# Two attention layers: other heads for the projections and statistics, gathers and additions in another order, scatters at the end of the iteration

## The edit

In layer zero the query projection moves from heads 4 and 5 to 3 and 4, and the value projection from 12 and 13 to 13 and 14, with their copies; the experts' weights are converted and loaded at other heads; keys are stacked behind the maxima; and both scatters of a unit are issued at the end of the iteration, for unit `u - 3` instead of `u - 4`. In the second layer's prologue the gathers, additions and turns are in another order. In its loop the statistics of unit `u + 4` move from head 8 to head 13, the normalisation from head 13 to head 1 of the next iteration, and the eight additions from heads 0 to 7 to heads 0, 1, 4, 6, 7, 8, 9 and 12. In both layers the first two transposed scores and exponentials are in the prologue. The new function `transposed` holds what stood in the loop.

```diff
@@ -211,7 +211,7 @@
         def load_ctx(sp, n):
             sp.dma_start(cin[:, n % 2], ctx_t(n)).then_inc(ctx_loaded[n % 2], 16)
 
-        XT_AT, Q_AT, K_AT, V_AT = (0, 4, 8, 12) if routing else (9, 12, 1, 5)
+        XT_AT, Q_AT, K_AT, V_AT = (0, 3, 8, 13) if routing else (9, 12, 1, 5)
         MT_AT, WO_AT = 10, 13
         NORM, NORM_AT = 4, 13
         LEAD = H // 2
@@ -252,7 +252,9 @@
             counters["dve"] += [stats2_done, mv2_done, logits_done, best_done, where_done, hot_done, took_done, ranked, prod_done, posf_done, pos_done, acc_done]
             counters["pool"] += [var2_done, rstd2_done, minus_done, shift2_done, xlo2_done]
 
-        HIGH_AT = {2: (0, 0), 3: (0, 2), 5: (1, 0), 6: (1, 2)}
+        HIGH_AT = {4: (0, 0), 5: (0, 2), 8: (1, 0), 9: (1, 2)}
+        ADD_AT = (0, 1, 4, 6, 7, 8, 9, 12)
+        FIRST = 2
         ITERATIONS = range(UNITS + (4 if routing else 2))
 
         def run_units(step):
@@ -404,11 +406,15 @@
                             sp.wait_ge(st_done, c1 + t_at[n - KQ, H - 1] + 1)
                         if routing:
                             stack_queries(n)
-                        stack_keys(n)
+                        else:
+                            stack_keys(n)
                     if live(u + 1):
                         stack_maxima(u + 1)
-                    if not routing and live(n):
-                        stack_queries(n)
+                    if live(n):
+                        if routing:
+                            stack_keys(n)
+                        else:
+                            stack_queries(n)
                     n = u - 2
                     if routing and live(n):
                         sp.wait_ge(xhi2_done, c1 + n + 1)
@@ -502,21 +508,19 @@
                 def first_added():
                     identities()
                     gather(0)
+                    gather(1)
                     column_of_ones()
-                    gather(1, 0, 4)
                     factors(0)
-                    gather(1, 4, 8)
-                    gather(2, 0, 4)
+                    gather(2, 0, 5)
                     factors(1)
-                    gather(2, 4, 8)
-                    gather(3, 0, 5)
+                    gather(2, 5, 8)
+                    gather(3, 0, 6)
                     factors(2)
-                    gather(3, 5, 8)
-                    for n in range(3):
-                        add_output_bias(n)
+                    gather(3, 6, 8)
                     gather(4)
                     factors(3)
-                    add_output_bias(3)
+                    for n in range(4):
+                        add_output_bias(n)
 
                 first_routed() if routing else first_added()
 
@@ -553,24 +557,24 @@
                         if u == 0:
                             pool.wait_ge(clo_done, c1 + n)
                         context_parts(n)
-                    if routing and live(u - 4):
-                        scatter(u - 4, 0)
                     if routing and 2 * u + 1 < EARLY:
-                        for e in (2 * u, 2 * u + 1):
-                            expert_low(e)
+                        expert_low(2 * u)
                     n = u + NORM
                     gather(u + 5, 0, 5)
                     if live(n):
                         factors(n)
                     gather(u + 5, 5, 8)
+                    if routing and 2 * u + 1 < EARLY:
+                        expert_low(2 * u + 1)
                     if live(n):
                         add_output_bias(n)
                     n = u - 2
                     if routing and live(n):
                         pool.wait_ge(xhi2_done, c1 + n + 1)
                         nc.gpsimd.tensor_tensor(xh[:, n % 2, :, 1], xn2[:], xh[:, n % 2, :, 0], ALU.subtract).then_inc(xlo2_done, 1)
-                    if routing and live(u - 4):
-                        scatter(u - 4, 1)
+                    if routing and live(u - 3):
+                        for q in range(QT):
+                            scatter(u - 3, q)
 
                 run_units(step)
                 if unused is not None:
@@ -689,6 +693,9 @@
                     normalize(3)
                     maxima_high(0)
                     query_high(2)
+                    act.wait_ge(table_set, 16)
+                    for k in range(FIRST):
+                        exps(0, k)
 
                 def first_added():
                     context_high(0)
@@ -726,9 +735,7 @@
                     for k in range(H):
                         if routing and k == 13 and live(u - 2):
                             turned(u - 2)
-                        if live(u):
-                            if routing and u == 0 and k == 0:
-                                act.wait_ge(table_set, 16)
+                        if live(u) and not (u == 0 and k < FIRST):
                             exps(u, k)
                         if routing and k == 9 and live(u - 2):
                             norm_again(u - 2)
@@ -755,14 +762,18 @@
                             project_high(u + 3, 2, k_done, ps_b, bk, ks_stacked, kh_done)
                         if k == 11 and live(u):
                             numerators(u, 0)
-                        if k == (15 if adding and u == 0 else NORM_AT) and live(u + NORM):
+                        if routing and k == NORM_AT and live(u + NORM):
                             normalize(u + NORM)
+                        if adding and k == 1 and u > 0 and live(u + 3):
+                            normalize(u + 3)
                         if k == V_AT + 2 and live(u + 3):
                             copy_values(u + 3, ps_b)
-                        if routing and k in (12, 14) and 2 * u + 1 < EARLY:
-                            e = 2 * u + 2 + (k == 14)
-                            act.wait_ge(e_low, 2 * (e - 1))
-                            route.load_expert(act, e, e_loaded[e % 2])
+                        if routing and k == 14 and 2 * u < EARLY:
+                            act.wait_ge(e_low, 2 * (2 * u + 1))
+                            route.load_expert(act, 2 * u + 2, e_loaded[0])
+                        if routing and k == 2 and 1 <= u and 2 * u <= EARLY:
+                            act.wait_ge(e_low, 2 * (2 * u))
+                            route.load_expert(act, 2 * u + 1, e_loaded[1])
                     if feed is not None:
                         if 0 <= u - 5 < FEED_PARTS:
                             feed.split_high(act, u - 5)
@@ -1009,22 +1020,24 @@
                     key_low(1)
                     context_low(3)
                     norm_low_part(0)
+                    add_experts(1)
                     query_low(0)
+                    statistics(1)
                     output_bias()
-                    add_experts(1)
-                    statistics(1)
                     key_low(2)
                     for k in range(H):
                         maximum(0, k)
-                        if k == 10:
+                        if k == 4:
                             norm_low_part(1)
-                        if k == 14:
+                        if k == 9:
                             query_low(1)
-                    maxima_low(0)
-                    add_experts(2)
+                        if k >= 8:
+                            add_expert(2, k - 8)
                     statistics(2)
                     for k in range(LEAD):
                         maximum(1, k)
+                        if k == 1:
+                            maxima_low(0)
                         if k == 6:
                             norm_low_part(2)
                     query_low(2)
@@ -1065,8 +1078,8 @@
                             add_expert(3, 2 * k + 1)
                         if adding and u == 0 and k == 3:
                             statistics(3)
-                        if adding and live(u + 4) and (k - 7 if u == 0 else k) in range(8):
-                            add_expert(u + 4, k - 7 if u == 0 else k)
+                        if adding and live(u + 4) and (k - 7 in range(8) if u == 0 else k in ADD_AT):
+                            add_expert(u + 4, k - 7 if u == 0 else ADD_AT.index(k))
                         if k == 5 and live(u - 1):
                             invert(u - 1, 1)
                             weigh(u - 1, 1)
@@ -1077,7 +1090,7 @@
                             dve.wait_ge(ahi_done, c1 + n + 1)
                             dve.wait_ge(wo_done, c1 + n)
                             nc.vector.tensor_tensor(alo[:], ps_a[:], ahi[:], ALU.subtract).then_inc(alo_done, 1)
-                        if k == (15 if adding and u == 0 else 8) and live(u + NORM):
+                        if k == (8 if routing else 13 if u else 15) and live(u + NORM):
                             statistics(u + NORM)
                         if k == K_AT + 2 and live(u + 3):
                             project_low(u + 3, 3, kh_done, ps_b, bk, ks_stacked, kl_done)
@@ -1179,6 +1192,19 @@
```

(41 more changed lines are left out.)

## The computation

```python
x = x + _L0_xattn_ref(_layernorm(x), ctx_1024, ctx_1024, mask, Wq, bq, Wk, bk, Wv, bv, Wo, bo)   # 16 sequences of 256, 16 heads of 16
x = x + _L0_ffn_ref(_layernorm(x), ...)      # top 4 of 16 experts per token, softmax of their logits as weights
x = x + _L1_xattn_ref(_layernorm(x), ctx_1024, ctx_1024, Wq, bq, Wk, bk, Wv, bv, Wo, bo)         # attends across the batch: 256 groups of 16
x = x + _L1_ffn_ref(_layernorm(x), w_gate, w_up, w_down)   # down(silu(gate(x)) * up(x))

def _L1_xattn_ref(query, key, value, ...):
    scores = jnp.einsum('bhnd,chnd->hnbc', q, k) * scale
    p = jax.nn.softmax(scores, axis=-1)
    out = jnp.einsum('hnbc,chnd->bhnd', p, v)
    return jnp.einsum('bnd,ed->bne', out, Wo) + bo
```

## The kernel as it stood

| | us |
|---|---|
| median of 3 runs | 1423.49 (1423.31 to 1426.23) |
| profiled execution, its own time | 1418.93 |
| its span | 1417.1 |
| PE busy in the span | 1139.3 (80%) |
| DVE busy | 986.6 (70%) |
| ACT busy | 716.6 (51%) |
| POOL busy | 843.7 (60%) |

### Profiler output for the unedited kernel

The page is one execution under the profiler, slowest core; times in us unless marked ns, Lnnn a source line. Parts: engine busy times, 40 slices in busy tenths (PEclk is TensorE's granted clock), DMA queues, the critical chain, the costliest instruction groups (busy, mean ns, idle before and its releaser), DMA issues. The chain is left out here.

```text
span 1417.1 us, 34896 instructions
## 1 busy us (share of the span) xinstructions
PE 1139.3 (80%) x10915; PEld 849.0 (60%) x10916; DVE 986.6 (70%) x2345; ACT 716.6 (51%) x1379; POOL 843.7 (60%) x933
## 2 busy tenths in 40 slices
PE   5788889999882088899999996457888888739997
PEld 3455566666542067779999995334666666515554
DVE  7767777878743189878888887576788887424552
ACT  3467657676661045445555553224556666524442
POOL 4768665656466456677777773667776660015663
PEclk8999999999995589999999999677999999959999
DMA  7444443331210156753433364554565552022221
GB/s 203 105 128 109 120 74 76 84 77 54 54 33 24 26 168 193 93 122 122 120 121 119 122 149 125 131 134 116 168 187 145 135 132 63 27 70 72 89 74 61
DMA packets 139526, 149.66 MB, mean 106 GB/s; under 512 B 39888, under 2 KB 114640, under 8 KB 139352
## 3 DMA queue, kind: packets, MB, share of 16 engines
q1 hardware_dynamic: 112672, 97.51, 24.7%
q0 software_dynamic: 17920, 37.84, 11.4%
q10 hardware_dynamic: 8800, 12.59, 3.0%
HBM read 83.90 MB, written 38.40 MB: 86 GB/s over the span
## 5 line engine op out<-in xcount | busy, mean ns | idle before, releaser
L588 ACT ACTIVATE l_pt<-l_ps_t 128x512 f32<-128x512 f32 (+1 forms) x512 | 244.3, 494 | 221.5 <-PE l_ps_t L1297 216.8
L924 DVE TENSOR_REDUCE l_mx<-l_ps_s 128x2 f32<-128x512 f32 (+1 forms) x512 | 275.9, 549 | 113.1 <-PE l_ps_s L1179 111.7
L1778 PE MATMUL cp_ps_g<-cp_xt,ro_wexp 128*128 128x256 f16 x1920 | 226.9, 276 | 10.4 <-ACT cp_xt L1708 9.4
L1614 POOL DMA_INDIRECT cp_rows<-moe_rows,cp_now x160 | 164.1, 1026 | 72.0 <-DVE cp_now L1667 32.4
L1778 PEld LDWEIGHTS cp_ps_g<-cp_xt,ro_wexp 128*128 x1920 | 185.9, 99 | 35.0 <-issue 12.4
L466 POOL DMA_INDIRECT l_picked<-expert_rows,ah_slots x128 | 134.0, 1047 | 41.8 <-issue 40.2
L536 POOL DMA_INDIRECT row_tokens<-l_token_id,ro_pos x128 | 125.8, 982 | 42.1 <-issue 41.4
L1619 POOL TENSOR_TENSOR cp_a_lo<-cp_act_f,cp_a_hi 128x512 f16<-128x512 f32 x80 | 93.5, 1168 | 64.4 <-ACT cp_a_hi L1747 62.4
L1739 ACT ACTIVATE cp_sg<-cp_gate 128x512 f32<-128x512 f32 x80 | 50.4, 630 | 143.1 <-DVE cp_gate L1673 143.1
L1179 PE MATMUL l_ps_s<-ro_wexp 96*128 96x256 f16 x512 | 101.2, 281 | 15.7 <-DVE l_mx L924 10.3
L1789 PE MATMUL cp_ps_y<-ro_wexp,cp_a_hi 128*128 x640 | 109.6, 273 | 4.5 <-POOL cp_a_lo L1619 2.4
(11 more groups left out here) (270 smaller groups left out, 2786.0 us busy)
## 6 DMA issues: line engine op xcount, KB each, us to landing
expert_rows<-cp_yout SPq DMA_DIRECT2D x80, 256.0 KB
x<-l_yout SPq DMA_DIRECT2D x64, 128.0 KB
ro_wexp<-l_nat SPq DMA_DIRECT2D x96, 64.0 KB
ro_wexp<-l_nat SPq DMA_DIRECT2D x48, 128.0 KB
l_ks<-l_nat SPq DMA_DIRECT2D x96, 64.0 KB
l_qs<-l_nat SPq DMA_DIRECT2D x48, 128.0 KB
ro_raw<-in_gate_up ACTq DMA_DIRECT2D x10, 512.0 KB, 4.3
l_cin<-in_ctxT SPq DMA_DIRECT2D x16, 256.0 KB, 5.4
```

The lines of the kernel that those rows point to most:

```text
L588: nc.scalar.activation(pt[:, h % 8], ps_t[:, at % 2, :, 0:span], ACT.Exp).then_inc(exp_done, 1)
L924: nc.vector.reduce_max(mx[:, n % 2, :, 8 * (k % 2) + k // 2], ps_s[:, at % 2, :, 0:span], AX_X).then_inc(max_done, 1)
L1614: nc.gpsimd.indirect_dma_start(rows[:, n, h], None, route.rows_dram[:, :], bass.IndirectOffsetOnAxis(ap=now[:, n, h:h + 1], axis=0)).then_ ...
L1778: last = nc.tensor.matmul(ps_g[:, b, m], route.wexp[:, bass.ds(e, 1), cols:cols + P].rearrange("p o n -> p (o n)"), xt[:, b, part, c], sta ...
```

## A guess before measuring

The prediction took TensorE to bound layer zero's loop, and layer two's loop to be closed through VectorE. Its terms, -13 - 5 - 5 + 15 = -8 us, gave 1415 us, range 1394 to 1436.

## Measured

The kernel now needs 3.2% more time.

| | before | after |
|---|---|---|
| median, us | 1424.41 (1423.31 to 1426.23, 4 runs) | 1466.31 (1463.51 to 1467.37, 4 runs) |
| ratio | | 1.0317, 95% interval 1.0288 to 1.0347 |
| span of the profiled execution, us | 1417.1 | 1461.7 |
| PE / DVE / POOL busy, us | 1139.3 / 986.6 / 843.7 | 1153.7 / 978.0 / 835.5 |

A forecast was written before the change was run, and what follows sets the result against it.

The forecast's parts named there:

- layer zero's loop would gain 13 us: Layer zero's loop: nearly all of TensorE's 24.3 us of waits for VectorE's copies goes; 24 less 11, so -13 us.
- The 11 us taken off for the values' late copy: Layer zero's loop: the values' copy ends one head before the norm's next turn, costing perhaps 0.8 us in 13 units.
- the scatters issued an iteration sooner would give 5 us: Layer zero's end, GpSimd: scatters issued an iteration sooner leave four fewer when the layer closes, -5 us.
- the prologue of the second layer would give 5 us: Layer two's prologue: unit one's additions fill VectorE's 3.7 us idle for a query copy, so statistics come earlier, -5 us.
- the late statistics would cost 1.5 us in each of ten units: Layer two's loop: statistics at head 13 delay factors and gathers 3.7 us; 1.5 us for ten units, +15 us.
- the allowance for idle time: Layer two's loop: VectorE's about 2.8 us of idle time in a period of 18.1 us absorbs the later gathers.
- The strongest case for slower, 1435 us: Late gathers hold VectorE 2.7 us in ten units, layer zero gains only 5 us: +27 - 15, about 1435 us.

## Looking back

### Why the change made the kernel slower, and where the prediction failed

**The cause.** The order in GpSimd's queue, met by late statistics, made the kernel slower. In the second attention's loop GpSimd issues, in order, five gathers of expert rows for unit u + 5, then the norm's factors of unit u + 4, which wait for VectorE's statistics, then the last three gathers. VectorE's first addition of unit u + 5, at head 0 of the next iteration, needs all eight gathers. The change moved the statistics from head 8 to head 13. That pushed the three gathers behind the moment in which VectorE wants their rows, and its statistics are what they wait for: a ring. It went from 10.2 + 7.9 = 18.1 us to 13.8 + 9.7 = 23.5 us per unit, ten times, and the loop from 243.7 to 300.1 us. With all eight gathers of the loop put ahead of the factors and nothing else of the changed kernel altered, it took 0.979 of the time of the kernel before instead of 1.032. The loop's change alone (additions, statistics and normalisation), on the kernel before, gave 1.043; with the loop's additions and statistics put back in the changed kernel it was 0.9965.

The prediction added up -13, -5, -5 and +15 us to -8. The spans show -1.0, -5.0, -4.9 and +56.4 us, and with -0.9 us elsewhere +44.6. Point by point:

- **That layer zero's loop would gain 13 us, since TensorE's 24.3 us of waits for VectorE's copies of the projections would go, was wrong.** Layer zero came out 1.0 us shorter. The wait did go, but in its place TensorE waited 15.7 us instead of 8.1 for ScalarE's exponentials to free the buffers of transposed scores, 8.6 instead of 1.9 us for VectorE's maxima, 4.9 us ahead of the transposes of the routed norm and 7.0 us for the copy of the values, the last two new: 26.2 us more against 24.3 gone. The steady period was 23.4 to 23.9 us before and 23.8 us after; with the two projections put back it was a flat 23.4 us. The failed step is that a wait of the bounding engine, once removed, was counted as time gained (TensorE was taken to set the pace there): its work only met the next buffer. The 11 us taken off for the values' late copy were of the right kind, and 7.0 were measured; the other three waits, 19.2 us, stood in the sum with nothing.
- **That the scatters issued an iteration sooner would give 5 us was right.** Behind layer zero's last output 26 scatters were left before and 22 after, and from that output to the experts' first fill it is 45.8 us before and 40.9 us after.
- **That the prologue of the second layer would give 5 us was right**: 117.5 us before, 112.6 us after, to unit 0's output. Its order changed in several places and no run separates them. Unit one's additions now stand in the gap ahead of the query copy, which shrank from 3.71 to 0.55 us:

```profile
910.22 0.87 DVE L843 SCALAR_TENSOR_TENSOR l_nat<-l_ps_b,ah_bq,l_nat 128x256 f16<-128x256 f32 x2 [0.55 <-ACT l_nat L625]
```

- **That the late statistics would cost 1.5 us in each of ten units named the right mechanism, with the wrong size; this is the miss that set the sign.** The loop lost 56.4 us instead of 15. The failed step is the allowance for idle time: the factors were foreseen 3.7 us later, and then the 2.8 us in which VectorE idled per period were let absorb most of it. But these 2.8 us lie in the part of the period in which the ring runs through GpSimd's gathers, so using them shortens nothing. Before, VectorE worked without a gap from the first addition to the statistics, GpSimd waited 2.68 us for these, and VectorE waited 0.25 us for the rows, so what was added to any part of the ring came on top of the period. That is so in the first five of the ten periods; in the other five, of 18.7 to 18.9 us, no wait for rows shows, so there was some slack, by an estimate 0.7 us, if rows landed there as in the others (3.9 us from the last gather to the addition, against 3.2). The first part grew by 3.6 us, as the 3.7 foreseen: the later statistics, with 1.34 us of waiting for TensorE just after the stall in it. The second part, for which the prediction added nothing, grew by 1.8 us, as the last rows were usable 5.0 us after their gather began instead of 3.2.
- **The strongest case for slower, 1435 us, stopped short too.** It let the late gathers hold VectorE for 2.7 us in each of ten units, half of the 5.6 us measured, and had neither the later landing nor the wait for TensorE in it.

A second effect rides on the stall. TensorE stands still while VectorE waits, and the clock granted to it falls. The windows of one period after, by stretch (PE, PEld, DVE, ACT and POOL busy with counts, then the granted clock, the DMA share and GB/s):

```profile
1062.70:1068.60 5.90, 2.28 (x26) 1.95 (x22) 0.05 (x1) 1.97 (x5) 5.34 (x6) 0.91 0.93 213
1068.60:1075.00 6.40, 5.15 (x43) 3.61 (x44) 4.97 (x15) 0.96 (x3) 3.96 (x5) 0.55 0.69 184
1075.00:1082.40 7.40, 6.75 (x91) 5.14 (x90) 7.26 (x20) 4.61 (x13) 0.00 (x0) 1.00 0.03 8
```

TensorE waited 4.52 us for the maxima up to 1069.50. In the 6.4 us behind the stall its clock was 0.55, so most of that stretch ran at the lower level, 1.2 GHz; then it was back at 2.4 GHz. (The Trainium skill, page "TensorE: Matmul & The Clock Gate", section "Part 1: The HAM clock gate", says that the throttled state is the default and activity releases it; the trace agrees, with 0.55 in the stretch behind the stall and 1.00 in the next.) Over a whole period PE was busy 17.0 us after (clock 0.85) against 15.3 us before (clock 1.00), for the same work. How much of the 5.4 us per unit the clock makes was not isolated; the 1.34 us that VectorE waited for scores in this stretch is where it would enter the ring.

That the last gathers land later because of other traffic is argued, not shown: from the start of the last gather to the first addition the SP engine's queue moved 821 packets in 5.0 us in the changed kernel (stacked queries and keys, the next `x`, the stored output, the next context are issued about then) and 266 in 3.2 us before, twice as many per microsecond. (The Trainium skill, page "DMA: Bandwidth & Descriptors", section "Queues, rings and completion order", has each DMA engine take packets from its queues in turn; the two counts and the landings of 5.0 and 3.2 us fit that.) No run here moved the traffic alone.

### What to carry to other kernels

Before you move a producer within a software pipeline, close the ring: follow its consumer through every in-order queue until it comes back to the producer, and add up durations including the landing of transfers, without the waits. If that sum is near the period, each added microsecond is paid in full in every iteration, and the idle time of an engine on the ring absorbs none. In an in-order issuing queue, put the transfers whose inputs are ready ahead of any instruction that waits for another engine: here that one edit turned +3.2% into -2.1%.

### What the runs showed of the hardware that was not expected

- In each of the ten periods TensorE stood still once, for 3.9 to 7.0 us, and the period's mean granted clock was 0.80 to 0.87, against 1.00 before. In the period read, the 6.4 us behind a standstill of 4.5 us had 0.55, the 7.4 us behind these 1.00.
- From the start of the last of three indirect gathers of 128 rows to the use of their rows it took 3.2 us in the kernel before and 5.0 us in the changed one, with the same 0.95 us in GpSimd's record; the DMA engines' busy share in that stretch was 0.54 before and 0.86 after.
